# A fused cross-attention and routed feed-forward kernel: the final sums in six groups instead of eight, one of them on TensorE

**Profiler page.** The page is one execution under the profiler, slowest core; times in us unless marked ns, Lnnn a source line. Parts: engine busy times, 40 slices in busy tenths (PEclk is TensorE's granted clock), DMA queues, the critical chain, the costliest instruction groups (busy, mean ns, idle before and its releaser), DMA issues.

```text
span 271.4 us, 6500 instructions
## 1 busy us (share of the span) xinstructions
PE 212.4 (78%) x1750; PEld 182.3 (67%) x1751; DVE 174.3 (64%) x671; ACT 160.6 (59%) x610; POOL 149.0 (55%) x194
## 2 busy tenths in 40 slices
PE   3949999999999999999781219998998998997000
PEld 3729788887788788887660107988987996995000
DVE  1865888878889888888864602564654564654076
ACT  2373888988888889888721103665665665664000
POOL 2498111556655555666558720776776776777200
PEclk9986999999999999999975555999999999999755
DMA  7710599222222222400001335333433343311395
GB/s 227 209 48 5 150 379 236 64 63 66 77 69 68 68 78 57 127 29 28 25 20 52 129 107 121 86 100 96 106 106 97 97 107 97 92 54 48 89 380 178
DMA packets 32000, 28.74 MB, mean 106 GB/s; under 512 B 4208, under 2 KB 29424, under 8 KB 31600
## 3 DMA queue, kind: packets, MB, share of 16 engines
q1 hardware_dynamic: 24816, 17.12, 23.0%
q0 software_dynamic: 3728, 8.46, 9.4%
q10 hardware_dynamic: 3440, 2.97, 3.6%
HBM read 17.97 MB, written 10.57 MB: 105 GB/s over the span
## 4 chain that ended last, share of the span: by engine, by line
PE 38%; DVE 22%; ACT 16%; issue 10%; DMA 6%; POOL 4%; SPq 1%; DVEq 1%; POOLq 0%; ACTq 0%
ACT prob L541 14%; PE s_ps L989 11%; PE q_ps L996 5%; PE k_ps L996 5%; DVE x L838 4%; PE v_ps L1001 3%; PE oT_ps L1001 2%; PE o_ps L944 2%; POOL rstd L498 2%; PE s_ps L905 2%; PE t_ps L982 2%; DMA x_sb<-in_x 2%; DMA prod_sb<-results 2%; DVE x_now L725 1%; PE o_ps L982 1%
## 5 line engine op out<-in xcount | busy, mean ns | idle before, releaser
L514 POOL DMA_INDIRECT results<-yg,xt x64 | 61.2, 957 | 34.5 <-issue 17.4
L541 ACT ACTIVATE prob<-s_ps,nmax 128x128 f32<-128x128 f32 x128 | 45.6, 382 | 20.4 <-DVE nmax L636 20.4
L467 POOL DMA_INDIRECT lists<-xrow,slot x48 | 48.2, 1004 | 13.0 <-issue 12.7
L601 ACT ACTIVATE yg<-y_sb,xt 128x128 f32<-128x128 f32 x64 | 25.7, 402 | 28.1 <-DVE y_sb L824 28.1
L989 PE MATMUL s_ps<-w_sb,hidT 128*128 x256 | 40.0, 279 | 1.5 <-ACT hidT L604 1.5
L824 DVE TENSOR_TENSOR y_sb<-s_ps,b_sb 128x128 f32<-128x128 f32 x64 | 18.7, 292 | 30.3 <-PE s_ps L989 29.9
L989 PEld LDWEIGHTS s_ps<-w_sb,hidT 128*128 128x128 f32 x256 | 34.1, 194 | 2.5 <-issue 2.4
L498 POOL TENSOR_TENSOR rstd<-ve,neg_half 128x1 f32<-128x1 f32 x16 | 9.1, 566 | 47.1 <-DVE xrow L661 33.9
L541 ACT ACTIVATION_READ_ACCUMULATOR prob<-s_ps,nmax 128x1 f32 x128 | 28.2, 220 | 0.0
L632 DVE TENSOR_REDUCE smax<-s_ps 128x4 f32<-128x512 f32 x32 | 23.4, 731 | 5.0 <-PE s_ps L905 4.1
L777 DVE TENSOR_TENSOR prob<-prob,rsum 128x512 f32<-128x512 f32 x32 | 23.5, 736 | 1.1
(11 more groups left out here) (137 smaller groups left out, 498.3 us busy)
## 6 DMA issues: line engine op xcount, KB each, us to landing
xt<-lists SPq DMA_DIRECT2D x64, 65.0 KB, 1.9
w_sb<-in_L_ffn_W SPq DMA_DIRECT2D x32, 128.0 KB
b_sb<-in_L_ffn_b SPq DMA_DIRECT2D x1, 2048.0 KB, 8.7
prod_sb<-results SPq DMA_DIRECT2D x4, 384.0 KB, 6.6
prod_sb<-results ACTq DMA_DIRECT2D x4, 384.0 KB, 7.6
lists<-filling ACTq DMA_DIRECT2D x1, 1040.0 KB, 10.6
b_sb<-in_L_ffn_b SPq DMA_DIRECT2D x1, 1024.0 KB, 10.9
results<-yg,xt POOLq DMA_INDIRECT x64, 2.2
```

The source lines that it names most:

```text
L467: pool.indirect_dma_start(lists, bass.IndirectOffsetOnAxis(ap=slot[q][:, k:k + 1], axis=0), xrow[q][:, k, :], None).then_inc(listed[q], 16)
L514: pool.indirect_dma_start(results, bass.IndirectOffsetOnAxis(ap=xt[j][:, DEST:DEST + 1].bitcast(I32), axis=0), yg[j][:, :], None).then_inc ...
L541: last = nc.scalar.activation(prob[p][:, g, c, :], s_ps[g][:, c, :], ACT.Exp, bias=nmax[p][:, g, c:c + 1], scale=SCALE, accum_out=psum_row ...
L601: nc.scalar.activation(yg[k][:, :], y_sb[k % 2][:, :], ACT.Copy, scale=xt[k][:, GATE:GATE + 1]).then_inc(yg_ready, 1)
```

**Starting point.**

- time, median of 3 runs (lowest to highest): 273.29 us (272.12 to 273.67)
- profiled execution: its time, its span: 273.19 us, 271.4 us
- VectorE busy over the span: 174.3 us (64%)
- TensorE busy over the span: 212.4 us (78%)
- ScalarE busy over the span: 160.6 us (59%)
- product loads, from issue to landing, median: SyncE, ScalarE: 6.6 us, 7.6 us

**Reference program.**

```python
def reference(x, ctx, Wq, Wk, Wv, Wo, bo, gate, W1, b1, W2, b2):   # x, ctx: (16, 128, 128) f32
    x = x + cross_attention(layernorm(x), ctx, Wq, Wk, Wv, Wo, bo)  # 8 heads of 64
    h = layernorm(x)
    raw = softmax(h @ gate)                  # 16 experts
    w = raw on the top 3 experts, else 0;  w = w / sum(w)
    y = relu(h @ W1[e] + b1[e]) @ W2[e] + b2[e]   # for each expert e, hidden size 256
    return x + sum over e of w[e] * y[e]
```

**Patch.** Six groups of batches, of sizes 2, 4, 4, 2, 2 and 2, take the place of eight groups of two. The second group, batches 2 to 5, is summed on TensorE: four matmuls with the identity add `x1` and the three products up in a PSUM bank (`q_ps`, free by then), ScalarE copies the sum to `x1` and issues its store. VectorE sums the other five groups as before. SyncE now loads groups 0, 2 and 4 and ScalarE groups 1, 3 and 5.

```diff
--- before.py
+++ after.py
@@ -33,8 +33,9 @@
     STARTS = (0, 1) + tuple(range(GRP, B + 1, GRP))
     NG = len(STARTS) - 1
 
-    FIN = 2
-    NF = B // FIN
+    FINS = ((0, 2), (2, 6), (6, 10), (10, 12), (12, 14), (14, 16))
+    ON_PE = 1
+    NF = len(FINS)
     SCALE = DH ** -0.5
     H = w1.shape[2]
     HS = H // P
@@ -295,6 +296,9 @@
         sum_step = sem("sum_step")
         sum_ready = sem("sum_ready")
         out_done = sem("out_done")
+        t_sum = sem("t_sum")
+        pe_sum_ready = sem("pe_sum_ready")
+        pe_out_done = sem("pe_out_done")
 
         x_v = x.rearrange("b n d -> n b d")
         out_v = out.rearrange("b n d -> n b d")
@@ -356,16 +360,17 @@
             eng.dma_start(c_sb[p][:, :], ctx_in[bass.ds(b, 1), :, :].rearrange("a n d -> (a n) d")).then_inc(c_in[p], 16)
 
         def fin(g):
-            return slice(g * FIN, (g + 1) * FIN)
+            return slice(*FINS[g])
 
         def load_products(eng, first):
 
             for j in bufs:
                 eng.wait_ge(y_out[j], 16 * TURNS)
             for g in range(first, NF, 2):
+                lo, hi = FINS[g]
                 eng.dma_start(prod_sb[:, fin(g), :, :],
-                              results[g * FIN * N * TOP_K:(g + 1) * FIN * N * TOP_K, :].rearrange(
-                                  "(b n k) d -> n b k d", b=FIN, k=TOP_K)).then_inc(y_in[g], 16)
+                              results[lo * N * TOP_K:hi * N * TOP_K, :].rearrange(
+                                  "(b n k) d -> n b k d", b=hi - lo, k=TOP_K)).then_inc(y_in[g], 16)
 
         block = ctx.enter_context(nc.Block())
 
@@ -415,10 +420,14 @@
 
             tiles(tile_step, 0, sp, 0, SPARE + (IDLE - 1) * P)
             load_products(sp, 0)
+            done = 0
             for g in range(NF):
-                sp.wait_ge(sum_ready, g + 1)
-                sp.dma_start(out_v[:, fin(g), :], x1[:, fin(g), :]).then_inc(out_done, 16)
-            sp.wait_ge(out_done, 16 * NF)
+                if g != ON_PE:
+                    done += 1
+                    sp.wait_ge(sum_ready, done)
+                    sp.dma_start(out_v[:, fin(g), :], x1[:, fin(g), :]).then_inc(out_done, 16)
+            sp.wait_ge(out_done, 16 * (NF - 1))
+            sp.wait_ge(pe_out_done, 16)
 
         @block.gpsimd
         def _(pool):
@@ -605,6 +614,10 @@
 
             tiles(tile_step, LAG2, act)
             load_products(act, 1)
+            act.wait_ge(t_sum, 1)
+            nc.scalar.copy(x1[:, fin(ON_PE), :], q_ps[:, :, :]).then_inc(pe_sum_ready, 1)
+            act.wait_ge(pe_sum_ready, 1)
+            act.dma_start(out_v[:, fin(ON_PE), :], x1[:, fin(ON_PE), :]).then_inc(pe_out_done, 16)
 
         @block.vector
         def _(dve):
@@ -832,13 +845,17 @@
             tiles(tile_step, LAG2, dve, 1, E - 1)
 
             dve.wait_ge(x1_kept, B)
+            steps = 0
             for g in range(NF):
+                if g == ON_PE:
+                    continue
                 dve.wait_ge(y_in[g], 16)
                 for k in range(TOP_K):
                     add = nc.vector.tensor_tensor(x1[:, fin(g), :], x1[:, fin(g), :], prod_sb[:, fin(g), k, :], ALU.add)
                     if k < TOP_K - 1:
+                        steps += 1
                         add.then_inc(sum_step, 1)
-                        dve.wait_ge(sum_step, g * (TOP_K - 1) + k + 1)
+                        dve.wait_ge(sum_step, steps)
                 add.then_inc(sum_ready, 1)
 
         @block.tensor
@@ -1003,6 +1020,14 @@
 
             tiles(tile_step, LAG2, pe, 1, E - 1)
 
+            pe.wait_ge(x1_kept, B)
+            nc.tensor.matmul(q_ps[:, :, :], ident[:, :], x1[:, fin(ON_PE), :], start=True, stop=False)
+            pe.wait_ge(y_in[ON_PE], 16)
+            for k in range(TOP_K):
+                last = nc.tensor.matmul(q_ps[:, :, :], ident[:, :], prod_sb[:, fin(ON_PE), k, :],
+                                        start=False, stop=(k == TOP_K - 1))
+            last.then_inc(t_sum, 1)
+
 
 _INS = ["x", "ctx_1024", "L0_xattn_Wq", "L0_xattn_Wk", "L0_xattn_Wv", "L0_xattn_Wo", "L0_xattn_bo", "L0_ffn_gate",
         "L0_ffn_W1", "L0_ffn_b1", "L0_ffn_W2", "L0_ffn_b2"]
```

**Effect.** New time over old: 1.0065, so slower.

The changed kernel took 275.12 us (median of 20 runs, 273.63 to 276.97), the kernel before 273.27 us (20 runs): a ratio of 1.0065, 95% interval 1.0040 to 1.0089. The profiled execution of the changed kernel has a span of 273.2 us, of which the last stage is told here.

The account below looks back on a forecast made before the run. VectorE was taken to bound the last stage, but to wait for loads after the change: landing at 263.4 + 5.9 us of adds = 269.3 us, the old end, so no change, 273.2 us, range 272.1 to 274.3.

Parts of the forecast that it names:

- a sum that let the final adds end at 269.3 us: Last stage, VectorE: batches 6 to 9 land near 263.4 us, then 5.9 us of adds, ending at 269.3 us, the old end.
- end at the byte where its third load had ended before the change: SyncE's queue: batches 6 to 9, now its second load, end where its third load ended, near 263.4 us.
- the strongest way to a slower end: Queues share unevenly, batches 6 to 9 land with the last loads: sums 2.6 us later, 275.9 us; slower had chance 0.15.
- VectorE's work behind that landing: VectorE after batches 6 to 9 land: three wide adds (2.1 us) and nine others (3.8 us), 5.9 us.
- the add of 128x512: VectorE's wide add, three of them joined from six others: about 0.69 us each, 2.1 us for the three.
- The waiting of VectorE in place of adds: VectorE finishes its first group at 260.3 us, then waits three microseconds for batches 6 to 9.
- TensorE's side path: TensorE's group lands near 261 us; matmuls, ScalarE copy and a 2.2 us store end near 270 us, inside the span.
- its three matmuls: TensorE's sum of its group: three matmuls at no more than 4 x 0.42 us each.
- the copy: ScalarE's copy of TensorE's sum: no more than 4 x 0.37 us.
- the expected gain: VectorE: six adds taken away, 6 x 0.42 = 2.5 us; with wide adds, 7.2 us of adds instead of 10.1 us.

**Why the prediction was wrong.**

The prediction was no change, 273.2 us, by a sum that let the final adds end at 269.3 us; they ended at 270.97 us and the kernel took 275.12 us, 0.65% more than before.

**The cause.** The loads of batches 6 to 9, which VectorE needs next after its first group, landed 1.22 us later behind the first issue than assumed, because they were joined into one wide load and issued beside another wide load in the other queue. The end of the kernel is the landing of the products of batches 6 to 9 plus 5.9 us of adds and a store. The change loads batches 2 to 5 and 6 to 9 as two loads of 768 KB, one in ScalarE's queue and one in SyncE's. When SyncE's first load had been sent, its queue stood still (one packet of 263 from 259 to 260 us) while ScalarE's wide load had all 16 engines at 402 GB/s. By 261 us SyncE's queue had moved 0.55 MB and ScalarE's 0.94 MB, against 0.82 and 0.64 MB at the same point before. From there the queues shared evenly, so SyncE's wide load ran beside ScalarE's last ones and landed at 265.04 us, 9.7 us after the first issue. The stretch from the first issue to the last add grew from 14.30 to 15.65 us. With the eight narrow loads put back under the changed sums it was 14.50 us and the kernel took 273.56 us; with the six loads kept and all issued on one queue it was 13.46 us and the kernel took 272.62 us.

**The step that failed.** The prediction said that batches 6 to 9, as SyncE's second load, end at the byte where its third load had ended before the change, and so at the same moment, near 263.4 us. The byte was right, the moment was not: it carried the old split of the two queues over to loads of other sizes. In the packets of the trace SyncE's queue moved next to nothing for 1.3 us between its first and its second load, against 0.3 us in the kernel before. Counted from the first issue the landing was 9.72 us where 8.5 us were assumed, 1.22 us late. The profiled stage also began 0.42 us later, and 269.3 + 1.22 + 0.42 = 270.94 us, the measured end to 0.03 us. Uneven sharing of the queues was named as the strongest way to a slower end, 275.9 us if batches 6 to 9 land with the last loads, and was held too unlikely: anything slower by over 0.5% had a chance of 0.15. They landed 1.1 us ahead of the last load, so this way came true in the main, at a little less than its price.

**What held.** VectorE's work behind that landing was put at 5.9 us and took 5.90 us; the add of 128x512 was put at 0.69 us and takes 0.69 us at most, 0.72 us from start to start. The waiting of VectorE in place of adds was foreseen, and TensorE's side path ended well ahead, at 268.28 us where near 270 us was forecast: its three matmuls took 4.40 us, put at 5.0 us at most, and the copy 0.59 us, put at 1.5 us at most. That path is no part of the loss: with its group moved back to VectorE and the six loads kept, the stretch was 15.65 us again and the kernel took 274.90 us.

**Where the expected gain went.** Taking six adds from VectorE, with the loads and all other adds left as they were, shortened the stretch by 0.66 us of 2.5 us; the rest turned into a wait for the loads. The whole time was 272.94 us then, a ratio of 0.9994 with an interval on both sides of 1. Adding up batches 6 to 9 in adds of 128x512, which wait for the load of batches 8 and 9 too, gave that back (14.50 us), and the wider loads made it a loss (15.65 us).

The trace agrees where both queues send (0.57 and 0.55 MB from 261 to 264 us), and the microsecond with 262 packets to 1 fits a queue that had nothing ready.

**What stays open.** Why SyncE's second load sent nothing there, though it was issued at 255.75 us, is not shown. The packets give a hint: in all five profiled kernels with loads in two queues, the first packet of SyncE's second load moves 0.28 to 0.44 us before the last packet of ScalarE's first load ends (258.72 against 259.01 us in the kernel before, 259.98 against 260.26 us in the changed one). Counted from the first issue, SyncE's second load starts 4.7 us later where ScalarE's first load is wide (two kernels) and 3.7 to 3.8 us later where it is narrow (three kernels). No run widened or delayed ScalarE's first load alone, so this stays an observation.

And the medians differ by 1.85 us where the stage explains 1.35 us. In the profiles of these kernels the first load is issued anywhere from 254.9 to 256.3 us; among the four that do the same work up to there, the changed kernel and three of its variants, it is still anywhere from 254.9 to 255.7 us. So the other half microsecond can't be put down to the change.

**What to carry to other kernels.**

When the last stage waits for loads, write down for each consumer when its load lands, and do not take that from the bytes ahead of it in its own queue: read the traffic of each queue in short stretches, since two queues on the same engines need not get equal shares. A load that a consumer needs early is better not joined with one needed later: with eight narrow loads in both kernels, adding up batches 6 and 7 as soon as their own load was there, and not together with 8 and 9, shortened the stretch from 14.50 to 13.64 us. Issuing the six loads on one queue in the order of need landed batches 6 to 9 2.2 us earlier than on two queues. Taking work from an engine that runs right behind its loads saves only as much as its loads have landed ahead of it, 0.66 of 2.5 us here.

**What was not expected of the hardware.**

One queue alone moved 383 GB/s from 258 to 264 us, as much as two queues together in the same stretch of the changed kernel (382 GB/s). The Trainium skill, DMA: Bandwidth & Descriptors, section Issuing engines are not separate DMA queues, says that loads issued by several engines run on the same 16 DMA engines, and these two figures agree. What the second queue changed here was the order of the landings, and for the worse: in two queues batches 10 and 11 landed at 263.08 us and batches 6 to 9, needed before them, at 265.04 us.
